# Copies that spread queries and keys: four of twelve move from SyncE's queue to POOL's

## The diff under test

POOL's queue issues the four copies of low halves of each instance, once VectorE has written them and the tile is free. They count on a semaphore of their own, `low_in`. SyncE issues the eight copies of high halves and now waits for ScalarE's high halves, not for VectorE's low halves. Keys go before queries on both queues. Whoever reads `qk_wide`, and ScalarE before it writes `qk_parts` again, waits for both semaphores. POOL's list has eight new entries `at.qk`; all other lists are the same.

```
-embed:0 ... wide:1 head:1 ln2T:6 fb:6 av:2 qn:7 an:0 ff2:6 ab:7 nm:0 att:7 ...
+embed:0 ... wide:1 head:1 at.qk:0 ln2T:6 fb:6 av:2 qn:7 an:0 ff2:6 at.qk:1 ab:7 nm:0 att:7 head:2 av:3 an:1
+a1.o:0 z:0 fb:7 at.qk:2 ln2T:7 wide:2 at.qk:3 ff2:7 an:2 a1.o:1 head:3 an:3 z:1 at.qk:4 a1.o:2 z:2 at.qk:5 at.qk:6
+a1.o:3 a2.r4:0 z:3 at.qk:7 a2.o:0 ...
...
-    _n = 12 + (BEFORE[_p] >= 0 and INSTANCES[BEFORE[_p]][0] == "a2")
+    _n = 8 + (BEFORE[_p] >= 0 and INSTANCES[BEFORE[_p]][0] == "a2")
+    LOW.append(16 * 4 + (LOW[BEFORE[_p]] if BEFORE[_p] >= 0 else 0))
...
+        low_in = [sem(f"low_in{z}") for z in range(NWIDE)]
+        SPREAD_HI = [(kind, s, j) for kind in "kq" for s in SLOTS_HI[kind] for j in range(2)]
+        SPREAD_LO = [(kind, s, j) for kind in "kq" for s in SLOTS_LO[kind] for j in range(2)]
+        def wide_rows(z, kind, s, j):
+            base = (AP2 if kind == "k" else 0) + G * j
+            return qk_wide[z][s::SLOTS, base:base + G, :].bitcast(f32)
+        def part_rows(kind, o, j):
+            at = 64 * (kind == "k") + 32 * j
+            return qk_parts[at:at + 32, o, :, :].bitcast(f32)
 @@ SyncE
-                    sp.wait_ge(done["at.qk"], i + 1)
+                    sp.wait_ge(hi_set, i + 1)
...
-                    for kind, base in (("q", 0), ("k", AP2)):
-                        for o, slots in enumerate((SLOTS_HI[kind], SLOTS_LO[kind])):
...
+                    for kind, s, j in SPREAD_HI:
+                        sp.dma_start(wide_rows(z, kind, s, j), part_rows(kind, 0, j)).then_inc(wide_in[z], 16)
 @@ POOL
+                elif part == "at.qk":
+                    z, before = WIDE_AT[i], BEFORE[i]
+                    if before < 0:
+                        pool.wait_ge(wide_set[z], 2)
+                    else:
+                        pool.wait_ge(full["at.s"], 6 * (before + 1))
+                    pool.wait_ge(done["at.qk"], i + 1)
+                    for kind, s, j in SPREAD_LO:
+                        nc.gpsimd.dma_start(wide_rows(z, kind, s, j),
+                                            part_rows(kind, 1, j)).then_inc(low_in[z], 16)
 @@ ScalarE, at.qk; the same for TensorE at a2.m and at.s
                         act.wait_ge(wide_in[WIDE_AT[i - 1]], WIDE[i - 1])
+                        act.wait_ge(low_in[WIDE_AT[i - 1]], LOW[i - 1])
```

More of the change, by code:

```diff
@@ L157 @@
 ln2T:3 ln1T:6 qn:5 att:4 fb:3 fb:4 ab:5 ln2T:4 att:5 qn:6 fb:5 ln2T:5 ff2:3 ff2:4 ln1T:7 ff2:5 ab:6 head:0 att:6
-wide:1 head:1 ln2T:6 fb:6 av:2 qn:7 an:0 ff2:6 ab:7 nm:0 att:7 head:2 av:3 an:1 a1.o:0 z:0 fb:7 ln2T:7 wide:2 ff2:7
-an:2 a1.o:1 head:3 an:3 z:1 a1.o:2 z:2 a1.o:3 a2.r4:0 z:3 a2.o:0 a2.o:1 a2.o:2 a2.o:3 fc2:0 a2.r4:1 a2.r4:2 fc2:1
-fc2:2 a2.r4:3 fc2:3
+wide:1 head:1 at.qk:0 ln2T:6 fb:6 av:2 qn:7 an:0 ff2:6 at.qk:1 ab:7 nm:0 att:7 head:2 av:3 an:1 a1.o:0 z:0 fb:7
+at.qk:2 ln2T:7 wide:2 at.qk:3 ff2:7 an:2 a1.o:1 head:3 an:3 z:1 at.qk:4 a1.o:2 z:2 at.qk:5 at.qk:6 a1.o:3 a2.r4:0 z:3
+at.qk:7 a2.o:0 a2.o:1 a2.o:2 a2.o:3 fc2:0 a2.r4:1 a2.r4:2 fc2:1 fc2:2 a2.r4:3 fc2:3
 """
@@ L206 @@
         _held[_at:_at + _size] = [(_part, _key[1] + 1)] * _size
-WIDE, BEFORE = [], []
+WIDE, LOW, BEFORE = [], [], []
 for _p, _z in enumerate(WIDE_AT):
     BEFORE.append(max([q for q in range(_p) if WIDE_AT[q] == _z], default=-1))
-    _n = 12 + (BEFORE[_p] >= 0 and INSTANCES[BEFORE[_p]][0] == "a2")
+    _n = 8 + (BEFORE[_p] >= 0 and INSTANCES[BEFORE[_p]][0] == "a2")
     WIDE.append(16 * _n + (WIDE[BEFORE[_p]] if BEFORE[_p] >= 0 else 0))
+    LOW.append(16 * 4 + (LOW[BEFORE[_p]] if BEFORE[_p] >= 0 else 0))
 EARLY_PROBS, LATE_PROBS = 5, 9
@@ L1249, in _ @@
                     pe.wait_ge(wide_in[WIDE_AT[q]], WIDE[q])
+                    pe.wait_ge(low_in[WIDE_AT[q]], LOW[q])
                     scores("a2.m", unit("a2.m", b, u), WIDE_AT[q], QUERIES, KEYS)
@@ L1259, in _ @@
                     pe.wait_ge(wide_in[WIDE_AT[i]], WIDE[i])
+                    pe.wait_ge(low_in[WIDE_AT[i]], LOW[i])
                     if a == "a2":
```

## The computation

```
h = tower(x)
h = h + attention(layernorm(h))       # softmax over the queries; "a1" in the kernel
h = h + routed_block(layernorm(h))    # softmax over the keys, then MLP and adapter; "a2"
# each attention, for every image b and head:
q = x @ Wq + bq;  k = x @ Wk + bk;  v = x @ Wv + bv
s = softmax(q @ k.T / sqrt(16));  o = s @ v
```

## The kernel as it stood

| | before |
|---|---|
| median of 3 runs | 369.06 us (364.32 to 372.05) |
| profiled execution, its own time | 367.11 us |
| profiled execution, span | 365.3 us |
| granted TensorE clock, mean | 0.991 |
| PE busy | 330.4 us, 90% |
| DVE busy | 241.6 us, 66% |
| ACT busy | 223.9 us, 61% |
| POOL busy | 95.2 us, 26% |
| chain that ended last, by engine | PE 47%, DVE 19%, ACT 10%, SP's queue 10%, DMA 5% |
| the copies (`parts<-parts`) | 96 issues of 96.0 KB, 2.3 us from issue to landing |

### Profiler output for the unedited kernel

The page is one execution under the profiler, slowest core; times in us unless marked ns, Lnnn a source line. Parts: engine busy times, 40 slices in busy tenths (PEclk is TensorE's granted clock), DMA queues, the critical chain, the costliest instruction groups (busy, mean ns, idle before and its releaser), DMA issues.

```text
span 365.3 us, 6986 instructions
## 1 busy us (share of the span) xinstructions
PE 330.4 (90%) x2488; PEld 262.3 (72%) x2488; DVE 241.6 (66%) x585; ACT 223.9 (61%) x521; POOL 95.2 (26%) x161
## 2 busy tenths in 40 slices
PE   8989989999999999887779788978989999999996
PEld 5436678988978899675557556645757578789895
DVE  0035568879888758749993989778998567314422
ACT  1023557989874855759879761899286924953221
POOL 0023246556426436241340320100020000000510
PEclk9999999999999999999999979999999999999999
DMA  7999810000000000224013440432500400000002
GB/s 247 405 421 365 213 51 2 2 3 0 2 0 3 1 2 2 65 69 127 3 27 104 121 141 1 115 79 70 135 2 14 123 0 3 2 2 0 2 0 86
DMA packets 10892, 27.47 MB, mean 75 GB/s; under 512 B 2260, under 2 KB 4172, under 8 KB 10348
## 3 DMA queue, kind: packets, MB, share of 16 engines
q1 hardware_dynamic: 9564, 25.05, 21.9%
q10 hardware_dynamic: 1296, 1.99, 1.5%
HBM read 16.69 MB, written 0.79 MB: 48 GB/s over the span
## 4 chain that ended last, share of the span: by engine, by line
PE 47%; DVE 19%; ACT 10%; SPq 10%; issue 7%; DMA 5%; POOL 1%; ACTq 0%; DVEq 0%; POOLq 0%
SPq L446 9%; PE psum L1113 7%; PE psum L1335 6%; DVE smax L910 5%; PE psum L1056 5%; PE psum L1082 4%; PE psum L1343 4%; DMA parts<-parts 4%; PE psum L1073 3%; PE psum L1215 3%; PE psum L1094 3%; ACT room L703 2%; DVE parts L889 2%; PE psum L1065 2%; DVE nrm L777 2%
## 5 line engine op out<-in xcount | busy, mean ns | idle before, releaser
L910 DVE TENSOR_REDUCE smax<-psum 128x4 f32<-128x1024 f32 x48 | 57.2, 1215 | 5.5 <-PE psum L1094 5.4
L469 POOL TENSOR_TENSOR vareps<-moments,epsilon 128x2 f32<-128x2 f32 x36 | 9.5, 265 | 188.6 <-DVE moments L771 188.5
L1056 PE MATMUL psum<-parts 128*128 128x256 f32 (+1 forms) x288 | 52.2, 329 | 0.7 <-POOL parts L480 0.4
L703 ACT ACTIVATE room<-psum,smax 128x256 f32<-128x256 f32 x96 | 44.1, 489 | 7.7 <-DVE smax L910 6.3
L1094 PE MATMUL psum<-parts 64*128 64x256 f32 x288 | 32.2, 318 | 14.5 <-DMA parts<-parts 3.3
L1056 PEld LDWEIGHTS psum<-parts 128*128 128x128 f32 x288 | 40.9, 189 | 6.1 <-issue 2.0
L1094 PEld LDWEIGHTS psum<-parts 64*128 64x128 f32 x288 | 22.1, 188 | 28.6 <-issue 23.2
L564 ACT ACT_TABLE_LOAD x24 | 30.8, 1283 | 6.4 <-issue 6.0
L1113 PE MATMUL psum<-room 128*128 128x512 f32 x64 | 30.7, 634 | 0.6 <-DMA room<-im 0.6
L1273 PE MATMUL psum<-room 128*32 128x256 f32 x384 | 26.0, 391 | 1.3 <-DVE room L931 0.9
L472 POOL TENSOR_TENSOR rstd<-vareps,minushalf 128x2 f32<-128x2 f32 x36 | 25.2, 699 | 2.8
(11 more groups left out here) (151 smaller groups left out, 683.9 us busy)
## 6 DMA issues: line engine op xcount, KB each, us to landing
parts<-parts SPq DMA_DIRECT2D x96, 96.0 KB, 2.3
room<-im SPq DMA_DIRECT2D x8, 512.0 KB, 9.1
room<-im SPq DMA_DIRECT2D x4, 1024.0 KB, 21.2
room<-wl SPq DMA_DIRECT2D x2, 768.0 KB, 11.3
lw<-wl SPq DMA_DIRECT2D x4, 256.0 KB, 17.9
a_w<-w_a SPq DMA_DIRECT2D x2, 432.0 KB, 18.2
out<-os SPq DMA_DIRECT2D x4, 192.0 KB, 1.9
rowp<-rows ACTq DMA_DIRECT2D x1, 578.0 KB, 17.0
```

The source lines that it names most:

```text
L703: last = nc.scalar.activation(probs[PROBS[k]][:, r, x, :], s[:, r, x, :], ACT.Exp, bias=smax[:, i, u % 2, h:h + 1], accum_out=ssum[:, b, u ...
L910: nc.vector.tensor_reduce(smax[:, q, u % 2, 4 * (u // 2):4 * (u // 2) + 4].rearrange("p (x r) -> p r x", x=2), slot(part, k).rearrange("p ...
L1056: last = mm(out_, stationary(x), moving(y), start=(n == 0), stop=(n == 2))
```

## Expected

Between 145 and 290 us the chain was taken to pass repeatedly through SyncE's queue of twelve copies, with TensorE busy 90% of the span. 369 - 8 + 3 = 364 us; predicted 363.5 us, range 353 to 373.

## On the chip

Slower: a run takes 0.72% more time than it did.

The changed kernel takes 368.21 us (median of 5 runs, 367.55 to 369.03), beside 365.66 us for the kernel before in the same measurement: a ratio of 1.0072 with a 95% interval of 1.0040 to 1.0103. It is slower, by little, and that is clear of the noise. The intervals, the medians of spans and the medians of the experiments leave out runs that were disturbed; the wide range of the kernel before comes from those.

A forecast was written before the change was run, and what follows sets the result against it.

The forecast's parts named there:

- 8 us gained: Copies of each instance land 3 us earlier; of TensorE's 8.4 us waiting for them, 8 us taken as gained.
- 3 us given back: POOL's in-order queue delays work behind its new issues; half of the delay reaches the chain, 3 us.
- an issue by POOL: POOL's four low-half copies per instance: up to 1.1 us per issue, all in after about 6.7 us.
- strongest way to a slower end: POOL issues of 2 us or more: four land after over 10 us, normalisations held up, about 377 us.
- two places held up: On POOL, the second feed-forward low half at 190.4 us and reciprocal deviation at 202.7 us, each about 3 us late.

## Afterwards

### Why the prediction was wrong

The forecast was 363.5 us: from 369 us, 8 us gained because the copies land earlier, 3 us given back because POOL's queue holds up other work. (That sum is 364; nothing stands for the last 0.5 us.) The kernel takes 368.21 us against 365.66 us, a ratio of 1.0072, so the direction was wrong. That the time lies within the stated range, 353 to 373 us, is luck in part: the 369 us was a median of three runs that spread from 364 to 372 us, and the kernel before takes 365.87 us in the median of 30. The same sum from there forecasts 361 us.

**The copies do land earlier, as forecast, and an issue by POOL is cheap.** The forecast allowed up to 1.1 us for one; it takes 0.53 us in the median and 0.75 us at most, which also rules out its strongest way to a slower end, issues of 2 us or more (the 377 us named for that had no sum behind it). SyncE's eight issues end 5.1 to 5.3 us after they start, where the twelve took 7.5 to 8.0 us, and TensorE's waits for copies are gone from the profile.

**The step that failed first is the gain.** The prediction said that TensorE waits 8.4 us for the copies and took 8 us as gained. Those 8.4 us are two rows for the same five waits: 5.1 us of the weight load (PEld) and 3.3 us of the matmul that starts with it. And right behind most of them stood another wait. TensorE's timeline in the kernel before, and at the same groups in the changed one:

```profile
172.40 0.30 PEld L1094 LDWEIGHTS psum<-parts 64*128 64x128 f32 x4 [1.04 <-DMA parts<-parts]
172.40 0.50 PE L1094 MATMUL psum<-parts 64*128 64x256 f32 x4 [0.84 <-DMA parts<-parts]
...
238.87 0.50 PE L1094 MATMUL psum<-parts 64*128 64x256 f32 x4 [0.69 <-DMA parts<-parts]
...
251.88 0.50 PE L1094 MATMUL psum<-parts 64*128 64x256 f32 x4 [0.31 <-DMA parts<-parts]
...
293.06 0.98 PE L1094 MATMUL psum<-parts 64*128 64x256 f32 x12 [1.21 <-DMA parts<-parts]
```

```profile
172.82 0.50 PE L1113 MATMUL psum<-parts 64*128 64x256 f32 x4 [0.56 <-ACT room L722]
...
241.01 0.50 PE L1113 MATMUL psum<-parts 64*128 64x256 f32 x4 [0.15 <-ACT room L727]
241.92 1.54 PE L1101 MATMUL psum<-a_w,room 96*128 96x192 f32 x8 [0.41 <-ACT room L727]
...
254.19 0.50 PE L1113 MATMUL psum<-parts 64*128 64x256 f32 x4 [0.26 <-ACT room L722]
...
294.07 0.99 PE L1113 MATMUL psum<-parts 64*128 64x256 f32 x12
```

The wait of 0.84 us became one of 0.56 us for ScalarE, that of 0.69 us became 0.15 and 0.41 us for ScalarE, that of 0.31 us became 0.26 us. Only two went in full, the last one, 1.21 us, and one of 0.25 us at 265.76 us. So 3.3 us of waits became 1.4 us, 1.9 us gained instead of 8. The last wait isn't the same in every run: in the kernel before with only a weight load moved to POOL it did not occur.

What earlier copies are worth was measured in two ways. With SyncE alone issuing all twelve, the high ones first and 1.2 us earlier, TensorE's work from 59 us to its last group took 298.59 us instead of 300.55 us; with the four low copies left out, it took 298.51 us. Both say 2.0 us, each from one execution, where 0.8 us can be chance. By the median spans the first gained 2.75 us and the second, whose copies are the fewest, 0.95 us (361.30 and 363.1 us against 364.05 us). So the gain is 1 to 3 us. As a chain the copies had 13% of the span before, 9% in SyncE's issues and 4% in landings; that share said what ended last, not how far behind the next cause was.

**The main cause of the loss is where POOL issues.** The prediction named the mechanism, POOL's list being in order, and sized it at 3 us: two places held up by about 3 us each, half of which reaches the chain. It costs 4.35 us: the changed kernel has a median span of 365.7 us, and the same kernel with the four copies of instances 0, 2 and 3 put behind the work they held up has 361.35 us, with every copy still on POOL's queue. That kernel takes 364.20 us, a ratio of 0.9937 to the kernel before. Instance 3 alone accounts for 2.05 us (363.65 us with only that place changed), the two others for the remaining 2.3 us. The place at instance 0 wasn't in the forecast. In the profile, the four issues at 202.89 us hold up a reciprocal deviation that stood at 202.72 us before until 205.04 us. VectorE, in order too, then stands idle for it, as its timeline in the changed kernel shows; before, the same instruction started at 203.99 us with no wait:

```profile
203.74 1.21 DVE L929 TENSOR_REDUCE smax<-psum 128x4 f32<-128x1024 f32 x1
206.07 1.27 DVE L796 TENSOR_SCALAR nrm<-xs,moments,rstd 128x129 f32<-128x129 f32 x2 [1.11 <-POOL rstd L480]
```

POOL was free again 2.7 to 3.0 us after VectorE's low halves, so the size of one hold-up was right. That half of it reaches the chain was too mild: at the last place the work behind was needed by VectorE at once, VectorE's maxima queued up behind it, and TensorE then waited 1.56 us for VectorE. By TensorE's timelines, one execution each, the kernel with the three places later is 2.8 us quicker past instance 3 than the changed one, 1.2 us quicker past instance 0, and not quicker past instance 2. The kernel with only instance 3's place later gains the 2.8 us alone.

These gains are more than the hold-up undone, for past instances 0 and 3 that kernel is also 0.7 and 1.7 us quicker than the kernel before, in which POOL issues nothing. At instance 0 the profiles show one difference: a short instruction of VectorE on 128x16 numbers (`qrec`), 0.17 us in the median, takes 1.07 us in the kernel before and 1.65 us in the changed one, while POOL computes; with the places later POOL issues copies at that time, and it takes 0.17 us. At instance 3 they show another clock.

**Part of that cost comes through TensorE's clock.** Busy times and granted clock by stretches (us, then busy time and count of PE, PEld, DVE, ACT and POOL, then the clock, DMA share and GB/s), for the kernel before, the changed one, and the one with the three places later:

```profile
206.00:210.00 4.00, 3.02 (x15) 2.58 (x16) 3.92 (x10) 3.75 (x16) 0.90 (x2) 0.78 0.53 145
210.00:214.00 4.00, 4.00 (x20) 2.90 (x23) 2.98 (x7) 3.03 (x15) 0.00 (x0) 0.50 0.91 277
214.00:218.00 4.00, 2.64 (x30) 1.45 (x29) 3.89 (x13) 3.22 (x15) 0.89 (x2) 0.87 0.13 48
```

```profile
206.00:210.00 4.00, 1.47 (x10) 0.94 (x10) 3.86 (x10) 2.42 (x12) 1.04 (x3) 0.82 0.98 255
210.00:214.00 4.00, 3.96 (x14) 3.15 (x16) 3.01 (x5) 3.86 (x17) 0.85 (x2) 0.50 0.43 146
214.00:218.00 4.00, 4.00 (x28) 2.13 (x24) 3.89 (x9) 3.04 (x14) 0.00 (x0) 0.50 0.01 4
```

```profile
206.00:210.00 4.00, 2.92 (x20) 2.36 (x20) 3.93 (x8) 4.00 (x18) 0.81 (x2) 1.00 0.98 257
210.00:214.00 4.00, 2.26 (x27) 1.14 (x25) 3.89 (x11) 4.00 (x19) 0.68 (x2) 1.00 0.18 64
214.00:218.00 4.00, 3.14 (x28) 1.80 (x28) 3.96 (x8) 0.48 (x3) 1.21 (x2) 0.72 0.00 0
```

A granted clock of 0.50 is the lower level, 1.2 GHz. In the kernel before and in the changed one it falls in the stretch from 206 us on, in which TensorE was busy for 3.02 us before and for 1.47 us in the changed kernel. The kernel before is back at the upper level after 215 us, the changed one still at the lower at 218 us. With the places later the clock stays at the upper level until after 214 us. So a fall of the clock that the kernel before has too is put off with the issues, which is in the 1.7 us above. A fall near 192 us that the kernel before lacks is not part of the 4.35 us, for it stays with the places later (0.69 and 0.77 between 190 and 194 us). Over the runs the clock averaged 0.985 in the changed kernel, 0.992 in the one before, and 0.992 with POOL's three places put later. How much of the 4.35 us is clock and how much is waiting was not separated.

**A last part lies outside the span and was not foreseen at all.** The time is 1.83 us above the span in the kernel before (median of 30 runs, 1.79 to 1.89) and 2.77 us above it in the changed one (5 runs, 2.51 to 3.05): 0.94 us. Other orders of POOL's list give little of it back: 2.80 us with the three places later, 2.57 us with one.

The sum, by medians against the 30 runs of the kernel before: what the change brings with good places 361.35 - 364.05 = -2.7 us, places +4.35 us, outside the span +0.94 us, together +2.6 us. A ratio of 1.0072 on 365.87 us is also 2.6 us. That the first two give the measured spans is so by how they were taken. The -2.7 us is earlier copies and the gains beyond the hold-up together, and up to about 1 us of it may be chance in the first loads, since in the profile of that kernel TensorE was already 1.2 us ahead at 59 us.

What stays open: the rival, that copies issued by POOL cost in themselves, holds for the 0.94 us, and for 0.6 us that pass between VectorE's low half and POOL's first issue, which are part of each hold-up. Holding POOL without moving any copy gave a ratio of 1.0035 (1.0000 to 1.0070), less than the places are worth. The stand-in held POOL for about 2.3 us after the low halves, the real issues for 2.7 to 3.0 us; whether that is all of the difference was not tested.

### What to carry to other kernels

A wait that the chain names is worth only what lies between it and the next wait behind it; leaving four of the twelve copies out showed, by 1 to 2 us, that no 8 us were to be had, and that can be tried before anything is moved. When work goes to an engine that looks idle (26% busy here), look up in its timeline what stands right behind the new entry and who needs that at once: three entries a place or two later were worth 4.35 us. Try the part of an edit that costs nothing first: SyncE's earlier start alone, with no second queue, gave 363.15 us.

### What the runs showed of the hardware that was not expected

- With 32 copies on POOL's queue the measured time is 2.57 to 2.80 us above the span (medians of three kernels: one place later, the changed kernel, three places later; single runs 1.94 to 3.08 us). With none it is 1.82 to 1.84 us, and with a single load 1.83 us. It grows with what POOL issues, or depends on what is issued; which, no run here tells.
- In all eight groups of the changed kernel 0.57 to 0.62 us pass between the end of VectorE's low half and POOL's first issue. POOL's idle powers, put at the same places without any copy, started 0.07 to 0.15 us after it. SyncE's first issue in the kernel before started 0.01 us after it (at 228.57 us).
- One VectorE instruction of 128x16 numbers takes 0.17 us in the median of its eight times. At 153.68 us in the kernel before, beside POOL's computing, it took 1.07 us, at 153.80 us in the changed kernel 1.65 us, and beside POOL's issues of copies, with the three places later, 0.17 us.
- In the changed kernel POOL's copies land 3.0 us after issue and SyncE's 3.1 us; SyncE's alone took 2.3 us before. With POOL's three places later it was 2.9 and 2.4 us, so a second queue in use doesn't make SyncE's landings slower by itself. The Trainium skill (DMA: Bandwidth & Descriptors, Specifications) gives about 1 us to the first byte on POOL's path and about 0.6 us on SyncE's. The medians of the kernel with three places later differ that way, by 0.5 us, those of the changed kernel do not; a landing is not a first byte, and the runs don't settle it.
- The 32 issues of POOL took 0.53 to 0.75 us each while VectorE was busy for 66% of the span. The Trainium skill (SBUF — State Buffer, SBUF: two separate sides) warns that some VectorE operations keep POOL from writing its descriptors. The spread of 0.22 us in the issues shows no sign of that here; the landings of POOL's copies spread from 2.4 to 4.5 us, but SyncE's do as well, from 2.2 to 4.7 us.
